# Attention outputs: middle banks copied by VectorE, one more unit in 16 scored from parts

**Profile.** How to read it: one execution, slowest core, us unless ns; L and a number is a source line. 1 busy time by engine, 2 the same in 40 slices (tenths; PEclk the granted TensorE clock), 3 DMA queues, 4 the chain that set the end, 5 groups by cost and what they waited for, 6 DMA issues and landing times. The chain is left out here.

```text
span 2024.6 us, 51654 instructions
## 1 busy us (share of the span) xinstructions
PE 1986.4 (98%) x15184; PEld 1816.7 (90%) x15184; DVE 1616.7 (80%) x5063; ACT 1606.0 (79%) x3902; POOL 639.8 (32%) x827
## 2 busy tenths in 40 slices
PE   7999999999998999999999999999999999998998
PEld 6888888888887999999999999999999999998997
DVE  2678777777767988888888888888888888876997
ACT  3278888888878888888888888888888888885554
POOL 0067667667662212212212212212212212220000
PEclk9999999999998999999999999999999999999999
DMA  6744444433357788788788788779789778781111
GB/s 180 193 136 128 120 121 130 125 112 103 105 170 229 257 277 296 258 278 300 251 281 299 254 278 302 261 269 303 255 274 302 262 268 302 263 287 58 43 53 48
DMA packets 344561, 426.61 MB, mean 211 GB/s; under 512 B 31953, under 2 KB 279633, under 8 KB 344466
## 3 DMA queue, kind: packets, MB, share of 16 engines
q1 hardware_dynamic: 307072, 292.95, 45.8%
q0 software_dynamic: 36288, 132.14, 19.2%
q10 hardware_dynamic: 1106, 0.38, 0.1%
HBM read 370.68 MB, written 54.67 MB: 210 GB/s over the span
## 5 line engine op out<-in xcount | busy, mean ns | idle before, releaser
L1192 PE MATMUL outs<-probs_t,v_seq 128*128 128x128 f32 x4096 | 541.0, 275 | 0.0
L984 DVE CUSTOM_DVE_ANT_0 scored<-scores,mask_rows 128x544 f32<-128x544 f32 x512 | 368.4, 720 | 168.7 <-issue 149.5
L1192 PEld LDWEIGHTS outs<-probs_t,v_seq 128*128 128x128 f32 x4096 | 497.6, 192 | 0.1
L1058 ACT ACTIVATE probs<-scored,top 128x544 f32<-128x544 f32 x512 | 388.4, 759 | 2.4 <-DVE top L984 2.3
L1087 ACT ACTIVATE probs_t<-cached_t 128x512 f32<-128x512 f32 x512 | 304.3, 594 | 41.2 <-PE cached_t L1173 39.6
L1069 ACT ACTIVATE k_hi<-k_seq 128x544 fp32r<-128x544 f32 x416 | 275.3, 662 | 42.6 <-PE scores L1159 41.1
L1173 PE MATMUL cached_t<-ident,probs 128*128 128x128 f32 x2048 | 308.3, 273 | 0.6 <-ACT probs_t L1087 0.6
L1003 DVE TENSOR_TENSOR k_lo<-k_seq,k_hi 128x544 fp32r<-128x544 f32 x416 | 294.6, 708 | 9.2 <-ACT k_hi L1069 7.5
L944 POOL COPY rows_now<-value_rows 128x4 uint32 (+1 forms) x63 | 19.7, 312 | 836.5 <-PE outs L1192 836.5
L946 POOL DMA_INDIRECT v_seq<-in_v_cache,rows_now x252 | 252.7, 1003 | 91.3 <-issue 91.0
L1159 PE MATMUL scores<-k_lo,q_hi 128*128 128x288 f32 x832 | 275.3, 331 | 5.4 <-DVE top L984 5.3
(11 more groups left out here) (181 smaller groups left out, 3555.1 us busy)
## 6 DMA issues: line engine op xcount, KB each, us to landing
k_seq<-in_k_turned SPq DMA_DIRECT2D x1024, 128.0 KB, 5.3
q_kept<-x_in SPq DMA_DIRECT2D x128, 256.0 KB, 2.3
q_seq<-q_kept SPq DMA_DIRECT2D x64, 512.0 KB, 6.7
mask_rows<-mask_rows_kept SPq DMA_DIRECT2D x64, 272.0 KB, 4.7
v_seq<-in_w_turned SPq DMA_DIRECT2D x48, 256.0 KB, 3.7
v_kept<-x_in SPq DMA_DIRECT2D x128, 64.0 KB, 2.4
v_seq<-in_wo_turned SPq DMA_DIRECT2D x16, 512.0 KB, 4.0
k_kept<-x_in SPq DMA_DIRECT2D x32, 256.0 KB, 2.3
```

Source lines behind the costliest of these rows:

```text
L984: nc.vector.tensor_tensor_reduce(scored[:, unit % 2, :], scores[:, FIRST:LAST], mask[par][:, :], -SCALE, 3.0e38, ALU.add, ALU.min, top[:, ...
L1058: nc.scalar.activation(probs[:, s, :], scored[:, unit % 2, :], ACT.Exp, bias=top[:, s:s + 1], scale=-1.0, accum_out=total[:, s:s + 1]).the ...
L1192: ins = nc.tensor.matmul(outs[:, i, quad * P:(quad + 1) * P], v_seq[par][:, c, h * D:(h + 1) * D], probs_t[:, unit % 2, c, :], start=(c == ...
```

**Timings so far.**

| what | value |
|---|---|
| time, median of 3 runs | 2030.49 us (2030.48 to 2031.82) |
| profiled execution, its time | 2026.42 us |
| profiled execution, its span | 2024.6 us |
| TensorE matmuls (PE) busy | 98% of the span |
| TensorE weight loads (PEld) busy | 90% |
| VectorE (DVE) busy | 80% |
| ScalarE (ACT) busy | 79% |
| GpSimd (POOL) busy | 32% |
| TensorE's granted clock, mean | 0.995 |

**Computes.**

```python
scores = jnp.einsum('bqhd,bkhd->bhqk', q, k_all) * SCALE
scores = jnp.where(valid[:, None, None, :], scores, -1e+30)
probs = jax.nn.softmax(scores, axis=-1)
o = jnp.einsum('bhqk,bkhd->bqhd', probs, v_all)
o = o.reshape(bsz, seqlen, HQ * D)
return jnp.einsum('bse,de->bsd', o, Wo)
```

**Modification.** VectorE copies banks 1 and 2 of `outs` at the end of its steps at lags HK+5 and HK+6; ScalarE keeps banks 0 and 3 at the lags they had. The single semaphore of the copies becomes two. In the last pair, where VectorE had copied banks 2 and 3, it now copies 1 and 2. Unit 7 of 16 is scored from parts, so that 14 of 16 are.

```diff
@@ -714,7 +714,7 @@
         LAST = FIRST + KEYS
         SLOTS = 4
         SPLITS, KEYS_AHEAD, QUERIES_AHEAD = 2, 3, 4
-        WHOLE = (0, 7, 8)
+        WHOLE = (0, 8)
         PAIR = 2 * HK
         QUADS = PAIR // OG
         ident = keep["ident"]
@@ -766,7 +766,8 @@
         cached_kept = sem("a_cached_kept")
         new_kept = sem("a_new_kept")
         pv_done = sem("a_pv_done")
-        outs_kept = sem("a_outs_kept")
+        outer_outs_kept = sem("a_outer_outs_kept")
+        middle_outs_kept = sem("a_middle_outs_kept")
         folded_done = sem("a_folded_done")
         folded_kept = sem("a_folded_kept")
         f_hi_made = sem("a_f_hi_made")
@@ -1035,18 +1036,25 @@
                 nc.vector.tensor_tensor(part_of(w[f"{name}_lo"], name, at), part_of(raw[name], name, at),
                                         part_of(w[f"{name}_hi"], name, at).bitcast(F32), ALU.subtract).then_inc(w_lo_made, 1)
 
-            def keep_last_outs(tile, unit):
-
-                if not last_visit(tile, unit):
-                    return
-                dve.wait_ge(pv_done, unit_count(tile, unit) + 1)
-                for bank in range(OG // 2, OG):
+            def keep_middle_outs(bank):
+
+                def keep(tile, unit):
+                    if unit % PAIR != PAIR - 1:
+                        return
+                    dve.wait_ge(pv_done, unit_count(tile, unit) + 1)
+                    if unit % UNITS == PAIR - 1:
+
+                        wait(dve, folded_done, tile + unit // UNITS)
+                    if isinstance(tile, int) and (tile, unit, bank) == (0, PAIR - 1, 1):
+
+                        dve.wait_ge(w_hi_made, IN_HEADS)
                     for half in range(2):
-                        dst, src = heads_of(bank, BPT - 2 + half, half)
+                        dst, src = heads_of(bank, unit // HK % BPT - 1 + half, half)
                         ins = nc.vector.tensor_copy(dst, src)
-                    ins.then_inc(outs_kept, 1)
-
-            pipeline(dve, TILES, UNITS, [(await_scores, HK), (mask_and_max, HK), (invert, HK + 1), (low_keys, HK - 2), (normalise, HK + 1), (low_queries, HK - QUERIES_AHEAD + 1), (scale_weights, 0), (low_weights, 0), (make_constants, 0), (keep_last_outs, HK + 4)])
+                    ins.then_inc(middle_outs_kept, 1)
+                return keep
+
+            pipeline(dve, TILES, UNITS, [(await_scores, HK), (mask_and_max, HK), (invert, HK + 1), (low_keys, HK - 2), (normalise, HK + 1), (low_queries, HK - QUERIES_AHEAD + 1), (scale_weights, 0), (low_weights, 0), (make_constants, 0)] + [(keep_middle_outs(bank), HK + 4 + bank) for bank in (1, 2)])
 
         @block.scalar
         def _(act):
@@ -1109,8 +1117,6 @@
                 def keep(tile, unit):
                     if unit % PAIR != PAIR - 1:
                         return
-                    if last_visit(tile, unit) and bank >= OG // 2:
-                        return
                     act.wait_ge(pv_done, unit_count(tile, unit) + 1)
                     if unit % UNITS == PAIR - 1:
 
@@ -1121,7 +1127,7 @@
                     for half in range(2):
                         dst, src = heads_of(bank, unit // HK % BPT - 1 + half, half)
                         ins = nc.scalar.activation(dst, src, ACT.Copy)
-                    ins.then_inc(outs_kept, 1)
+                    ins.then_inc(outer_outs_kept, 1)
                 return keep
 
             def first_folded(tile, unit):
@@ -1137,7 +1143,7 @@
                 act.wait_ge(w_lo_made, len(parts))
                 nc.scalar.activation(keep["folded"][:, bass.ds(t, 1), :], new_t[:, 0:1, :], ACT.Copy).then_inc(folded_kept, 1)
 
-            pipeline(act, TILES, UNITS, [(keep_folded, HK + 8), (first_folded, HK), (keep_turned, HK + 3)] + [(keep_outs(bank), HK + 4 + bank) for bank in range(OG)]
+            pipeline(act, TILES, UNITS, [(keep_folded, HK + 8), (first_folded, HK), (keep_turned, HK + 3)] + [(keep_outs(bank), HK + 4 + bank) for bank in (0, OG - 1)]
                      + [(exponentials, HK), (high_keys, HK - KEYS_AHEAD), (high_queries, HK - QUERIES_AHEAD), (high_weights, 0)])
 
         @block.tensor
@@ -1186,7 +1192,8 @@
                     wait(pe, v_loaded[par], loads_into(tile, unit) * 16 * CH)
                 if quad == 0:
 
-                    wait(pe, outs_kept, (pair_count(tile, unit) - 1) * OG + i + 1)
+                    kept, banks = (outer_outs_kept, (0, OG - 1)) if i in (0, OG - 1) else (middle_outs_kept, (1, 2))
+                    wait(pe, kept, (pair_count(tile, unit) - 1) * (OG // 2) + banks.index(i) + 1)
                 pe.wait_ge(cached_kept, n + 1)
                 for c in range(CH):
                     ins = nc.tensor.matmul(outs[:, i, quad * P:(quad + 1) * P], v_seq[par][:, c, h * D:(h + 1) * D], probs_t[:, unit % 2, c, :],
@@ -1210,7 +1217,8 @@
                 if unit % UNITS != UNITS - 1:
                     return
                 t = tile + unit // UNITS
-                pe.wait_ge(outs_kept, (t + 1) * (UNITS // PAIR) * OG)
+                pe.wait_ge(outer_outs_kept, (t + 1) * (UNITS // PAIR) * (OG // 2))
+                pe.wait_ge(middle_outs_kept, (t + 1) * (UNITS // PAIR) * (OG // 2))
 
                 wait(pe, new_kept, new_turned_by(t))
                 for h in range(HQ):
```

**Effect.** Slower: a run takes 2.3% more time than it did.

The changed kernel takes 2077.63 us (median of 4 runs, 2074.71 to 2079.14) against 2030.51 us: 47.1 us more, a ratio of 1.0231 with a 95% interval of 1.0219 to 1.0243. Its profiled execution has a span of 2074.8 us at a mean granted clock of 0.994 (before 0.995), so the clock has no part in it. The loss lies in attention: from the end of the first tile to the end of the last, 30 pairs (first and last copy of a tile's projection), it took 1127.5 us before (725.2 to 1852.7) and 1173.0 us now (727.3 to 1900.3), 1.52 us more a pair, at a granted clock of 1.00 in both.

A forecast was written before the change was run, and what follows sets the result against it. TensorE sets the pace in attention, with VectorE nearly as full in a fixed order. 2030.5 us + 46 lost to late copies - 4 gained by split scores = 2073 us, 8 in 10 between 2048 and 2084.

The forecast's parts named there:

- the first copy: VectorE's copying of a bank at the end of its step: pushes the masking of 1020.20 to about 1020.9.
- the second step: VectorE's next step, 2.02 us before, gains low keys and bank 2's copy: value product and next score some 1.5 us later.
- nothing behind gives it back: TensorE in attention has no slack after the late score: 31 pairs x 1.5 us = 46 us are lost.
- ScalarE's relief: ScalarE loses two banks of copies, which hardly delayed TensorE, so that returns little.
- the split score of unit 7: On TensorE, 0.84 us split against 1.08 us whole: 0.1 to 0.2 us a pair, 32 x 0.12 = 4 us gained.

**Why the prediction was right in its time and wrong in some of its terms.**

Units are counted within a pair of sequences, 16 a pair; there are 32 pairs. A step goes from one score of TensorE to the next.

The main cause of the loss: VectorE copies two banks of outputs, some 0.7 us each, at the ends of two steps running in which it had no room, and the next masking and TensorE's next value product wait for it. With the move of the copies alone, and the score of unit 7 left whole, the kernel took 2063.5 us against 2030.4 before, 33.2 us of the 47.1. With the same copies put where VectorE stood idle, everything else as changed, it took 2039.9 us, 37.7 us less than the 2077.6 us of the change.

- Forecast: the first copy pushes the masking to about 0.7 us later. Measured: TensorE's step from score to score there is 2.90 us in place of 2.16, 0.74 us; the masking itself came 2.90 us after the one ahead of it (1031.23 to 1034.13) in place of 2.23 (1017.97 to 1020.20), 0.67 us later. Right.
- Forecast: the second step takes the second copy and also unit 7's low keys, so that bank 2 and the next score are some 1.5 us late in all. Measured: the two steps of TensorE grew by 0.74 and 0.76 us, 1.50 in all. The time and the mechanism are right, the parts less so. The forecast let VectorE's second step last 2.0 + 0.6 + 0.7 = 3.3 us, and it lasted 3.03: the low keys added 0.49 us, not 0.6, and the copy only 0.52 us (2.54 us with the copies alone, 2.02 before), though it takes 0.68 us (1031.47 to 1032.15 there), so 0.16 us of that step had been free. And the forecast's own end of that step, 1024.2 against a bank wanted at 1022.55, is 1.65 us late, which it booked as 1.5. That the sum came out at the measured 1.50 is luck in this part. The two halves of the change meet here: with the copies alone the second step grew by 0.34 us, and with the low keys alone, ScalarE keeping all copies, by 0.51 us.
- Forecast: nothing behind gives it back. Measured: the later steps are as they were, but for the 0.10 us that the split score saves, and 31 x 1.50 = 46.5 us stands beside a measured 47.1. Right.
- Forecast: ScalarE's relief returns little. This was given without a measured row, and with unit 7 whole no return is seen: with the copies alone moved, no step of TensorE is shorter than before. VectorE's short waits for ScalarE's high keys, about 0.24 us a pair, come behind the copy of bank 0, which stays on ScalarE: 7.5 us in all before, 7.3 us in the changed kernel. But the relief is worth more once unit 7 is split, because its high keys stand behind the copy of bank 1, which the change takes away: see below. The forecast did not see this link.
- Forecast: the split score of unit 7 gives back 0.1 to 0.2 us a pair, "32 x 0.12 = 4 us are gained". This step failed. The score itself is cheaper by 0.09 to 0.10 us (2.15 in place of 2.25), but the split also widens the query remainders of its group from three heads to four, on a VectorE that has no room in that step either: 2.44 us in place of 2.29. With that width alone added to the kernel before, the step took 2.43 us. So the term is not -4 us but, by the traces, 32 x (0.15 - 0.10), about +2 us. It was read from the score alone, without the parts that feed it.

The sum with the measured terms is 46.5 + 2 = 48 us, against 42 us in the forecast (2073 us) and 47.1 us measured; the forecast time was 4.6 us low, mainly for this reason.

The split of unit 7 was worse than the forecast made it: alone, with ScalarE keeping all copies, it costs 15.8 us (2046.2 us). Its low keys fall into the step that also holds query remainders, and there VectorE first waits 0.32 us for the high keys, which ScalarE makes behind its copy of bank 1. VectorE's step lasted 0.76 us longer than before, of which 0.26 us was slack. In the changed kernel with the copies in the idle stretch, where ScalarE has no such copy, the same split cost this step of TensorE 0.02 us. Copies and split alone add up to 49.0 us, nearly the 47.1 us of both together, but not for one reason: the split alone pays the wait for ScalarE, which the change removes, and in the change its low keys stand on top of a step that the copy has already filled.

**What to carry to other kernels.**

An engine that is busy 80% of the time may be full in just the steps into which work is moved: before moving work, lay one period of its timeline beside the pace-setting engine's and read the slack step by step. Where a cyclic order has a long step (here the pair's last products, 3.35 us), that is where the other engines have room; moving the copies there took back four fifths of the loss. And when one unit changes its form, count what is made for it in its group as well, and where the engine that makes its input stands.

**What the runs showed that I had not expected.**

The idle time that the profile writes beside the value product understates the loss. It is 0.56 us each time, 34.5 us in all, while the steps from score to score grew by 0.74 and 0.76 us, 46.5 us in all; the weight loads' column shows 49.2 us. The ends of matmul records are modelled, so the starts of like instructions one period apart were the better measure. The copy itself took nearly the same on both engines:

```profile
L1053 DVE COPY heads<-outs x128: 408/416/424, 680.1 to 1896.0; 128x256 f32<-128x256 f32 x128
...
L1123 ACT ACTIVATE heads<-outs x252: 377/406/462, 677.0 to 1848.3; 128x256 f32<-128x256 f32 x126
```

The first row is VectorE's in the changed kernel, a median of 416 ns, the second ScalarE's before, 406 ns; the loss did not come from a slower engine.
